# Retention stage: layer-norm scaling and statistics copies on ScalarE, residual as a ninth term of the sum over products

## What was changed

ScalarE takes over the scaling of x, in two activations per batch with a per-token scale and bias, and the copy of the new statistics into `x_stats`. The products of q and the sums are written with a gap after every eight, ScalarE copies x into the gap, and the reduction runs over nine terms instead of eight and writes x itself. So the separate addition of x goes, and with it a step of VectorE's own chain. VectorE's reduction now waits for ScalarE's copy of x, its `bn_aggr` for ScalarE's copy of the statistics before, and ScalarE's copies wait for VectorE's `bn_aggr`.

```diff
-        prod = sb("q_times_sum", [P, BT, KV])
-        acc = sb("retained", [P, BT, D])
+        terms = sb("q_times_sum_and_x", [P, BT, D, DH + 1])
...
-            def scale(b, u):
-                if not (isinstance(b, int) and b < 2):
-                    dve.wait_ge(xT_psum, b - 1)
-                for t in range(BT):
-                    last = dve.tensor_scalar(xn[:, u, t, :], core.x[:, bass.ds(b * BT + t, 1), :],
-                                             r1[:, bass.ds(b * BT + t, 1)], nm[:, bass.ds(b * BT + t, 1)],
-                                             ALU.mult, ALU.add)
-                last.then_inc(xn_ready, 1)
...
-                    dve.tensor_tensor(prod[:, t, :].rearrange("p (h e d) -> p h e d", h=H, e=DH), sums, q, ALU.mult
+                    dve.tensor_tensor(terms[:, t, :, 0:DH].rearrange("p (h e) d -> p h e d", h=H), sums, q, ALU.mult
                                       ).then_inc(prod_done, 1)
+                dve.wait_ge(residual_ready, b + 1)
                 for t in range(BT):
                     dve.wait_ge(prod_done, BT * b + t + 2 + BT)
-                    last = dve.tensor_reduce(acc[:, t, :], prod[:, t, :].rearrange("p (n d) -> p n d", d=DH), AXX,
-                                             ALU.add)
-                    c.link(last)
-                c.link(dve.tensor_tensor(core.x[:, bass.ds(b * BT, BT), :], core.x[:, bass.ds(b * BT, BT), :],
-                                         acc[:, :, :], ALU.add))
-
+                    c.link(dve.tensor_reduce(core.x[:, bass.ds(b * BT + t, 1), :], terms[:, t, :, :], AXX, ALU.add))
                 dve.memset(fence[:, :], 0.0)
...
                 c.link(last)
+                if not (isinstance(b, int) and b == 0):
+                    dve.wait_ge(stats_done, b)
                 dve.memset(fence[:, :], 0.0)
                 for t in range(BT):
                     last = dve.bn_aggr(bn_new[:, t, :], bn_raw[:, t, :])
-                c.link(last)
-                c.link(dve.tensor_scalar(core.stats[:, bass.ds(b * BT, BT), :], bn_new[:, :, :], 0.0, None, ALU.add))
+                last.then_inc(aggregated, 1)
...
-            act.preload_act_table(ACT.Copy)
-            with act.Fori(0, NB // 2) as j:
+            act.preload_act_table(ACT.Identity)
+            act.wait_ge(dve_done, 3)
+
+            def normalise(b, u):
+                for t in range(BT):
+                    last = act.activation(xn[:, u, t, :], core.x[:, bass.ds(b * BT + t, 1), :], ACT.Identity,
+                                          bias=nm[:, bass.ds(b * BT + t, 1)], scale=r1[:, bass.ds(b * BT + t, 1)])
+                last.then_inc(xn_ready, 1)
+
+            def residual(b):
+                if not (isinstance(b, int) and b == 0):
+                    act.wait_ge(aggregated, b)
+                act.activation(terms[:, :, :, DH], core.x[:, bass.ds(b * BT, BT), :], ACT.Copy).then_inc(residual_ready, 1)
+
+            def statistics(b):
+                act.wait_ge(aggregated, b + 1)
+                act.activation(core.stats[:, bass.ds(b * BT, BT), :], bn_new[:, :, :], ACT.Copy).then_inc(stats_done, 1)
+
+            def copies(b, u, more):
+                act.wait_ge(xT_psum, b + 1)
+                act.activation(xT[:, u, :], bank[u][:, 0:BT * P], ACT.Copy).then_inc(xT_ready, 1)
+                if more:
+                    normalise(b + 2, u)
+                act.wait_ge(qkv_psum, b + 1)
+                act.wait_ge(kv_ready, b + 1)
+                for t in range(BT):
+                    last = act.activation(qkv[:, u, t, :], bank[2 + t][:, 0:3 * D], ACT.Copy)
+                last.then_inc(qkv_ready, 1)
+                if not isinstance(b, int) or b >= 2:
+                    residual(b - 2)
+                if not isinstance(b, int) or b >= 3:
+                    statistics(b - 3)
```

More of the change, by code:

```diff
@@ L1770, in retention_stage @@
         cos_done, sin_ready, rope_ready, kv_ready = sem("cos_done"), sem("sin_ready"), sem("rope_ready"), sem("kv_ready")
-        sum_psum, prod_done, out_done = sem("sum_psum"), sem("prod_done"), sem("out_done")
+        sum_psum, prod_done = sem("sum_psum"), sem("prod_done")
+        residual_ready, aggregated, stats_done = sem("residual_ready"), sem("aggregated"), sem("stats_done")
         block = ctx.enter_context(nc.Block())
@@ L1805, in _ @@
             c.link(dve.memset(fence[:, :], 0.0))
-            before, PER_BATCH = c.count, 6
-            def scale(b, u):
-                if not (isinstance(b, int) and b < 2):
-                    dve.wait_ge(xT_psum, b - 1)
-                for t in range(BT):
-                    last = dve.tensor_scalar(xn[:, u, t, :], core.x[:, bass.ds(b * BT + t, 1), :],
-                                             r1[:, bass.ds(b * BT + t, 1)], nm[:, bass.ds(b * BT + t, 1)],
-                                             ALU.mult, ALU.add)
-                last.then_inc(xn_ready, 1)
+            before, PER_BATCH = c.count, 3
             def rotated_half(b, u):
@@ L1857, in _ @@
             dve.sem_inc(set_up, 1)
-            scale(0, 0)
-            scale(1, 1)
             rotated_half(0, 0)
             rotated_half(1, 1)
-            scale(2, 0)
-            with dve.Fori(0, NB // 2 - 2) as j:
+            rotated_half(2, 0)
+            finish(0, 0)
+            rotated_half(3, 1)
+            finish(1, 1)
+            with dve.Fori(1, NB // 2 - 2) as j:
                 for u in range(2):
-                    scale(2 * j + u + 3, 1 - u)
                     rotated_half(2 * j + u + 2, u)
                     finish(2 * j + u, u)
-            scale(NB - 1, 1)
             rotated_half(NB - 2, 0)
@@ L1904, in _ @@
             act.activation(tmp2[:, :], tmp[:, :], ACT.Sqrt).then_inc(sqrt_ready, 1)
-            act.preload_act_table(ACT.Copy)
-            with act.Fori(0, NB // 2) as j:
-                for u in range(2):
[L1908 to L1915, removed]
+            act.preload_act_table(ACT.Identity)
@@ new lines, in _ @@
+            normalise(0, 0)
+            normalise(1, 1)
+            for b in range(4):
+                copies(b, b % 2, True)
+            with act.Fori(2, NB // 2 - 1) as j:
+                for u in range(2):
+                    copies(2 * j + u, u, True)
+            for b in (NB - 2, NB - 1):
+                copies(b, b % 2, False)
+            residual(NB - 2)
+            statistics(NB - 3)
+            residual(NB - 1)
+            statistics(NB - 2)
+            statistics(NB - 1)
```

## The program it belongs to

```python
B, T, D = (32, 256, 128); H = 16; DH = 8
n = layernorm(x)
q, k, v = split(n @ W_qkv.T + b_qkv)              # 16 heads of 8
q, k = q * cos + rotate_half(q) * sin, k * cos + rotate_half(k) * sin
scores = einsum('bhtd,bhsd->bhts', q, k)
retention = scores * tril(ones((T, T)))           # causal, no softmax
out = einsum('bhts,bhsd->bhtd', retention, v)
x = x + out
```

## Where the time went without the edit

| what | value |
|---|---|
| time, median of 3 runs | 3210.45 us (3205.53 to 3217.36) |
| profiled execution: its time, its span | 3212.31 us, 3210.5 us |
| TensorE busy over the span | 2162.5 us, 67% |
| VectorE busy over the span | 2024.0 us, 63% |
| ScalarE busy over the span | 1111.7 us, 35% |
| GpSimd busy over the span | 1433.7 us, 45% |
| first transpose of the retention stage, last instruction of its finish | 2126.3 us, 2462.8 us |
| batches finished from 2160 to 2440 us | 28 |

### Its profile

How to read it: one execution, slowest core, us unless ns; L and a number is a source line. 1 busy time by engine, 2 the same in 40 slices (tenths; PEclk the granted TensorE clock), 3 DMA queues, 4 the chain that set the end, 5 groups by cost and what they waited for, 6 DMA issues and landing times. The chain is left out here.

```text
span 3210.5 us, 55122 instructions
## 1 busy us (share of the span) xinstructions
PE 2162.5 (67%) x14052; PEld 1475.9 (46%) x14053; DVE 2024.0 (63%) x5869; ACT 1111.7 (35%) x2153; POOL 1433.7 (45%) x1431
## 2 busy tenths in 40 slices
PE   3284577777777843843999995038886369999900
PEld 1172244444444422742788884013333358888800
DVE  7764687878878757668233555359998943336632
ACT  3121465555556631221444442011111224444400
POOL 0010222222222100107777777746663577777674
PEclk9597799999999976965999997569997579999955
DMA  2900222222222200021566553100001135556512
GB/s 70 309 0 4 66 70 68 61 66 68 68 61 66 58 11 1 0 86 49 156 169 169 166 166 108 51 15 0 0 0 72 44 116 169 167 158 169 148 56 85
DMA packets 336802, 269.87 MB, mean 84 GB/s; under 512 B 42380, under 2 KB 310354, under 8 KB 336210
## 3 DMA queue, kind: packets, MB, share of 16 engines
q1 hardware_dynamic: 202578, 151.46, 16.8%
q0 software_dynamic: 32768, 67.17, 6.7%
q10 hardware_dynamic: 101376, 50.34, 6.5%
HBM read 141.22 MB, written 125.83 MB: 83 GB/s over the span
## 5 line engine op out<-in xcount | busy, mean ns | idle before, releaser
L1137 DVE TENSOR_REDUCE att_maxima<-all_psum 128x2 f32<-128x512 f32 x512 | 346.9, 685 | 136.6 <-PE all_psum L794 118.1
L1330 POOL DMA_INDIRECT slots_x<-moe_b_x_scaled,moe_b_pos x256 | 255.9, 1000 | 140.5 <-issue 140.5
L1330 POOL DMA_INDIRECT slots_x<-moe_a_x_scaled,moe_a_pos x256 | 255.3, 997 | 128.0 <-issue 77.7
L923 ACT ACTIVATE att_exps<-all_psum 128x512 f32<-128x512 f32 x512 | 288.7, 584 | 56.9 <-PE all_psum L783 56.6
L1341 POOL DMA_INDIRECT moe_b_gathered<-slots_y,moe_b_pos x256 | 246.4, 963 | 88.3 <-issue 78.6
L1341 POOL DMA_INDIRECT moe_a_gathered<-slots_y,moe_a_pos x256 | 247.9, 968 | 83.9 <-issue 80.7
L783 PE MATMUL all_psum<-att_q_stack,att_k_stack 128*128 128x256 bf16 x1024 | 195.2, 279 | 73.3 <-ACT att_exps L923 40.0
L794 PE MATMUL all_psum<-att_k_stack,att_q_stack 128*128 128x256 bf16 x1024 | 202.0, 280 | 40.2 <-DVE att_maxima L1137 25.2
L1667 DVE TENSOR_SCALAR moe_a_lin<-all_psum 128x512 f32<-128x512 f32 x96 | 66.4, 691 | 248.2 <-ACT moe_a_act_glu L1505 247.8
L1667 DVE TENSOR_SCALAR moe_b_lin<-all_psum 128x512 f32<-128x512 f32 x96 | 66.4, 691 | 247.9 <-ACT moe_b_act_glu L1505 247.5
L1415 PE MATMUL all_psum<-moe_b_w,moe_b_slot_x_T 128*128 x768 | 185.0, 385 | 0.0
(11 more groups left out here) (493 smaller groups left out, 5269.8 us busy)
## 6 DMA issues: line engine op xcount, KB each, us to landing
slots_x<-zeros SPq DMA_DIRECT2D x48, 512.0 KB, 6.9
moe_a_slot_x<-slots_x SPq DMA_DIRECT2D x96, 256.0 KB
slots_y<-moe_a_slot_y ACTq DMA_DIRECT2D x96, 256.0 KB
moe_b_slot_x<-slots_x SPq DMA_DIRECT2D x96, 256.0 KB
slots_y<-moe_b_slot_y ACTq DMA_DIRECT2D x96, 256.0 KB
att_k_stack<-att_parts SPq DMA_DIRECT2D x192, 96.0 KB
att_parts<-att_qk_parts SPq DMA_DIRECT2D x64, 192.0 KB, 2.3
att_q_stack<-att_parts SPq DMA_DIRECT2D x128, 64.0 KB
```

Source lines behind the costliest of these rows:

```text
L923: act.activation(probs[:, c % RING, :], bank[B_ATT[c % 2]], ACT.Exp, scale=float(1.0 / np.sqrt(DH))).then_inc(exp_ready, 1)
L1137: dve.tensor_reduce(maxima[:, qt, CH * pair:CH * (pair + 1)], bank[B_MAX[c % 2]].rearrange("p (h k) -> p h k", h=CH), AXX, ALU.max).then_i ...
L1330: pool.indirect_dma_start(out=slots_x, out_offset=bass.IndirectOffsetOnAxis(ap=pos[:, t, k:k + 1], axis=0), in_=xs_all[:, t, :], in_offset ...
```

## A guess before measuring

VectorE was taken to set the retention stage's pace, then TensorE at 8.39 us per batch. 28 batches at 1.6 us give 45 us, with four at the ends 49 us, or 3161 us; predicted 3160 us, 3148 to 3178.

## Measured

Faster: a run takes 0.62% less time than it did.

The changed kernel takes 3192.63 us (median of 5 runs, 3185.47 to 3197.83) against 3210.45 us before: ratio 0.9938, 95% interval 0.9915 to 0.996. It is faster by about 18 us, 0.6%, not by 50. The profiled execution has a span of 3192.8 us.

A forecast was written before the change was run, and what follows sets the result against it.

The forecast's parts named there:

- the pace-setter: Retention stage: VectorE, busy 9.06 of 10.0 us per batch, sets the pace; TensorE, busy 8.39 us, waits for its products.
- TensorE's wait for VectorE's first product: Retention stage: TensorE idles outside its 8.39 us per batch, waiting for VectorE's products; it was to become the limit.
- the price of what left VectorE: VectorE, per batch: two scalings of 0.60 us, addition 1.04, statistics copy 0.87, 3.1 us together, plus 0.7 us idle time.
- 1.6 us: Retention stage, per batch: of 3.5 us taken off VectorE, only about this much reaches the end, as TensorE becomes the limit.
- The rival: Sine products on VectorE: ScalarE's copy of x or the new layout slows them to 1.5 to 1.7 us; no chance given.
- VectorE's turn: Retention stage after the change: VectorE needs 6.5 us per batch, perhaps 7.3 with new waits, below TensorE's 8.39 us.
- TensorE's turn: Retention stage: TensorE's busy 8.39 us per batch becomes the limit, somewhat shorter where the clock is full.
- The second loop: Sums, projection, copy of q, k and v, sine part, first product, next sums: 4.91 plus 1.94 us, 6.9 us, under TensorE's limit.
- the ninth term: VectorE's reduction per batch grows from 2.55 to about 2.87 us.
- room for the new work: ScalarE, 1.26 us of work per batch, takes about 1.5 us more; scaling two batches ahead, copies fitting into its waits.
- The forecast way to no gain: TensorE, busy without a pause, is granted clock 0.80 instead of 0.96: turn 10.1 us, time 3212 us; chances 0.03 same, 0.02 slower.

## Afterwards

### Why the prediction was wrong

**The direction was right, the pace-setter was not.** The prediction said that the change makes the kernel faster, and that VectorE, busy 9.06 of the 10.0 us of a batch, sets the pace of the retention stage. The time is 3192.63 us against 3210.45 us, 0.6% less. But the turn before was that of a loop between VectorE and GpSimd: VectorE's two products of a batch, then GpSimd's sum of the rotated parts, its two outer products and its cosine product (6.61 us from start to end), then the end of VectorE's scalings and its sine products (0.93 us), then the next two products (2.34 us). With 0.09 us between the products and GpSimd's sum that is 9.97 us. VectorE looked busy because part of its wait for GpSimd lay inside its instructions. TensorE's wait for VectorE's first product, which was to go, stayed: 33.6 us in 28 batches before, 36.0 us in 26 after.

**The step that failed: the price of what left VectorE.** The prediction took the two scalings, the addition and the statistics copy at the durations of their rows, 3.1 us per batch, and called them work that VectorE would no longer have. But more than half of that time was a wait inside the instructions. Where no GpSimd instruction ran beside them a scaling takes 0.34 us instead of 0.60, the addition 0.42 us instead of 1.04, the statistics copy 0.17 us instead of 0.87. That is 1.3 us of own work per batch; the other 1.8 us were spent standing beside GpSimd's outer products and cosine product. Such a wait does not leave with the instruction. VectorE came to its next instruction of that kind sooner, while GpSimd was still at the same work, and the wait went there: the two sine products grew from 0.86 to 3.12 us per batch, though nothing about them was changed. In the loop GpSimd's 6.61 us stayed as they were (its outer products 0.19 us shorter, its cosine product 0.19 us longer), and so did the products. Only the 0.93 us between the cosine product and the products fell, to 0.20 us, because the sine products now stand beside GpSimd's work and not behind it. So the turn of a batch fell by 0.73 us, from 9.97 to 9.24 us in the timelines, and not by 1.6 us.

**This is the main cause of the small gain, and it is shown from four sides.** With GpSimd's cosine product held back until the sine products were done, a change of one wait, the second sine product fell from 1.48 to 0.41 us, the turn to 8.16 us, and the changed kernel to 0.9832 of the kernel before. The same wait in the kernel before, which took the cosine product out of its loop, gave 0.9944. With the sine table in PSUM, so that only one input came from SBUF, both sine products took 0.42 us in the midst of GpSimd's outer products, the turn was 7.58 us and the kernel took 0.9779. With only the scaling moved the first sine product took over part of the wait (1.13 us), and with only the residual and the statistics moved the scaling did (1.39 us each). The time from the cosine product to the next products was 0.54 and 0.68 us there, against 0.93 us before, and either part alone gave 0.9955 and 0.9943. The rival, that ScalarE's new copy of x or the new layout with its gaps disturbs the sine products, fell: without that copy they took the same 1.64 and 1.48 us, and with the layout unchanged and the table in PSUM 0.42 us.

The Trainium skill, page "SBUF — State Buffer", section "Who interferes with whom", states that a VectorE instruction with two SBUF inputs contends with a GpSimd instruction that reads SBUF, that the two-port modes of copies and `tensor_scalar` do too, and that the later one blocks fully until the first is done, while a `tensor_reduce` never contends. The traces agree: the sine products and the addition, with both inputs in SBUF, ended 0.3 us after a GpSimd instruction, the statistics copy 0.03 us after the outer products, the second scaling, where only the residual and the statistics were moved, 0.08 us after the cosine product, the reduction took 1.34 us beside the outer products, and one input in PSUM freed the sine products.

**That VectorE's turn would be 6.5 to 7.3 us, and TensorE the limit, was therefore wrong for this kernel.** In the changed kernel VectorE stayed busy 93% of the time (224.5 us of the 240 us behind 2160 us) and TensorE still waited 1.4 us per batch. It was right for the kernel with the sine table in PSUM: there VectorE was busy 85% of a stretch and TensorE all of it.

**TensorE's turn was also mis-sized, without effect on the result.** The prediction took its busy time of 8.39 us per batch. With the sine table in PSUM TensorE, busy without a pause, needed 7.58 us. A part of the difference is the clock: where the kernel before had a granted clock of 1.00, TensorE was busy 32.4 us of 40, which is 8.1 us per batch. The rest is not explained. So the change without the collision (the table in PSUM) was worth 69 us, more than the 50 us forecast.

**The second loop was not the limit.** The prediction gave 6.9 us to a loop through TensorE's sums and projection, ScalarE's copy and VectorE's sine part. In the changed kernel the first sine product does start 0.15 us after that copy, but it ends when GpSimd's outer products do, and the second when the cosine product does. The loop that closes is the one through GpSimd, and what an earlier copy would do was not run. No run shows the 6.9 us either: with the table in PSUM the turn was TensorE's 7.58 us.

**Right in size:** the ninth term was forecast at 2.87 us for two reductions instead of 2.55. From the start of the first to the end of the second it is 2.91 us, of which 0.23 us is a gap between them. ScalarE had room for the new work, and GpSimd, busy 6.5 us per batch, did not limit by its amount of work. That it would limit by where its work lies was not considered. The forecast way to no gain, a lower clock for a busier TensorE, did not come: the granted clock was 1.00 from 2160 to 2400 us in the changed kernel, and 1.00 through 200 us of unbroken matmuls with the table in PSUM.

**Left open:** the stage is 24 us shorter between its first and last `bn_stats`, while the medians differ by 17.8 us, which the interval of the ratio allows (13 to 27 us). In the profiled execution the part ahead of that stretch is 1.5 us longer than before and the part behind it 4.8 us (753.1 against 748.3 us). The part behind was 752.7 and 753.9 us in the two other kernels with the whole change, 747.9 us with only the scaling moved, 747.7 us with only the residual and the statistics moved, 748.4 us in the kernel before with the cosine product held back, and 745.7 us with the whole change but for the copy of x. Most of it lies in the last mixture of experts, where GpSimd issues 256 indirect transfers that scatter x: from the first to the last of them it is 336.5 to 337.0 us in the three kernels with the whole change, and 331.7 to 332.6 us in the five others. Why is open. The kernel without the copy of x settles nothing here, as that stage then gets other numbers.

### What to carry to other kernels

Before the time of a VectorE instruction is counted as won, compare its duration with that of the same shape where GpSimd is idle. If it is longer and ends just behind a GpSimd instruction, the excess is a wait, and here it passed to the next VectorE instruction that takes both inputs from SBUF or scales from SBUF to SBUF. Then follow the turn around, from one start of an instruction to its next, through the engines that it waits for: a high busy share does not show which engine sets the pace. Look first at what stands side by side. Holding back GpSimd's cosine product, or giving VectorE's sine products one input in PSUM, won 37 and 51 us here on top of the 18 us of moving work to a third engine. What such measures are worth together is not the sum of what each is worth alone: the two parts of the change gave less together than their sum, the change and the order of GpSimd more.

### What the runs showed of the hardware that was not expected

- The wait is not one of bytes: the statistics copy, 4 numbers per partition, took 0.87 us beside GpSimd and 0.17 us alone.
- The blocking went both ways. GpSimd's cosine product took 1.45 us in the changed kernel, 1.27 us when it waited for the sine products or when their table was in PSUM. Its outer products took 2.04 us on average in the kernel before, with VectorE's addition beside them, and 1.95 us in the changed kernel.
- For the sine products the place of one input decides. The same product of 128x256 numbers took 1.64 us with the table of 16 numbers in SBUF and 0.42 us with it in PSUM, beside the same GpSimd work.
- ScalarE's scaling of a 128x128 tile out of SBUF took 0.48 us, as long as its copy of 128x384 out of PSUM (0.49 us), and the copy of 128x256 numbers of x into the gaps 0.67 us.
